# Expert tiles read back from a sorted table: late tiles ending at each expert's last row, and a reordered last attention and projection

## The edit

The padding stores go. Each region of the table now has 128 guard rows ahead of it, written once by one DMA, and the late tiles of an expert are anchored so that the last one ends at its last row; the first may reach back over rows that an early tile has done, so the seventeenth store waits for the first sixteen. The final counts come from the rank matmuls of the last group, and its places are found a pair of expert tiles earlier; the list of late tiles is worked out in steps amid the pairs and named after the same pair as before. GpSimd scatters both last groups ahead of all stores, and in the last group it normalises both halves of all tiles but the last, where VectorE did one half. Around the last tile's attention the order of expert pairs and projections changes. In the first and third step of every group the second half of a projection moves behind the fourth unit.

```diff
-            sp.wait_ge(pads_found, 1)
-            for e in range(EXPERTS // 2):
-                row = sp.value_load(pad_i[0:1, e:e + 1], min_val=0, max_val=EXPERTS * REGION - P)
-                sp.dma_start(table[bass.ds(row, P), :], pad_row[:]).then_inc(padded, 16)
+
             sp.wait_ge(tiles_found, 4)
-            sp.wait_ge(padded, 16 * EXPERTS)
-            sp.wait_ge(scattered, 16 * (TILES + 1))
+            sp.wait_ge(guarded, 16)
+            sp.wait_ge(scattered, 16 * TILES)
             for j in range(EARLY, FT):
                 rows_in(j)
...
+            sp.wait_ge(consts_made, 2)
+            sp.dma_start(table.ap().rearrange("(e r) c -> r e c", r=REGION)[0:P],
+                         pad_row[:].unsqueeze(1).to_broadcast([P, EXPERTS + 1, ROW])).then_inc(guarded, 16)
...
             def normalise(s, b2):
                 pool.wait_ge(inv_found, s + 1)
-                rows_of = soft[:, b2].rearrange("p j b k -> p (j b) k")
-                if s < TILES - TPG:
-                    nc.gpsimd.tensor_tensor(rows_of, rows_of, inv[:, b2].unsqueeze(2).to_broadcast([P, HEADS, SEQ]),
-                                            ALU.mult).then_inc(normed, 1)
-                else:
-
-                    even = rows_of[:, 0:PAIRS]
-                    nc.gpsimd.tensor_tensor(even, even, inv[:, b2, 0:PAIRS].unsqueeze(2).to_broadcast([P, PAIRS, SEQ]),
-                                            ALU.mult).then_inc(normed, 1)
+
+                n = HEADS if s < TILES - 1 else PAIRS
+                rows_of = soft[:, b2].rearrange("p j b k -> p (j b) k")[:, 0:n]
+                nc.gpsimd.tensor_tensor(rows_of, rows_of, inv[:, b2, 0:n].unsqueeze(2).to_broadcast([P, n, SEQ]),
+                                        ALU.mult).then_inc(normed, 1)
...
             def store(q):
+                if q == EARLY // 2:
+
+                    for b in range(EARLY):
+                        pool.wait_ge(stored[b], 16)
                 for n in of_pair(q):
                     j = 2 * q + n
                     pool.wait_ge(fout_done, j + 1)
...
             root_x2(last)
             scatter(last - 1, 1 - par)
-            store(0)
-            residual(last, par)
-            store(1)
             scatter(last, par)
-            for q in range(2, FPAIRS):
+            for q in range(FPAIRS):
                 store(q)
...
+                if g == GROUPS - 1:
+
+                    m = n + EXPERTS
+                    mm(to[:, n:m], ones_b[:], seen[:], start=True, stop=False)
+                    for t in range(TPG):
+                        last = mm(to[:, n:m], ones_b[:], onehot[:, t, :], start=False, stop=(t == TPG - 1))
+                last.then_inc(ranks_ready, 1)
...
                     next_unit(2)
-                    if valued:
+
+
+                    if valued and t % 2:
                         project(s - 2, t % 2, 1)
...
                     next_unit(3)
+                    if valued and t % 2 == 0:
+                        project(s - 2, t % 2, 1)
...
             s = TILES - 1
-            project(s - 1, 0, 0)
-            project(s - 1, 0, 1)
             pe.wait_ge(up_hi_in, 16)
             pe.wait_ge(up_rest, UP_PIECES)
             pe.wait_ge(pt_out, 2 * s)
             up(0, experts(0))
+            turn_rows(1)
+            project(s - 1, 0, 0)
             turn_probs(s, 1, 0)
-            turn_probs(s, 1, 1, S_BANK[1])
-            turn_rows(1)
-            pe.wait_ge(act_done, 2)
-            up(1, experts(1), lambda: attend_waits(s))
+            pe.wait_ge(o_out, 2 * s)
+            turn_probs(s, 1, 1, O_BANK[1])
+            project(s - 1, 0, 1)
+            turn_act(0, lambda: attend_waits(s))
             attend(s, TPG - 1, 1)
-            turn_act(0)
+            up(1, experts(1))
             turn_rows(2)
             project(s, 1, 0)
             project(s, 1, 1)
+            turn_normed(last - 1, 1 - par, T_BANK)
             e = experts(2)
             down(0, e)
-            turn_normed(last - 1, 1 - par, T_BANK)
             turn_act(1)
+            dots(last - 1, T_BANK)
             up(2, e)
-            dots(last - 1, T_BANK)
             for q in range(3, FPAIRS + 2):
 
-                if q == 4:
-                    pe.wait_ge(dots_taken, last)
-                    ranks(last - 1, T_BANK)
-                if q == 5:
-                    dots(last, T_BANK)
-                if q == 6:
-                    pe.wait_ge(dots_taken, GROUPS)
-                    ranks(last, T_BANK)
-                if q == 7:
-                    pe.wait_ge(ranks_taken, GROUPS)
-                    counts(GROUPS, T_BANK)
...
+                if q == 3:
+                    pe.wait_ge(dots_taken, last)
+                    ranks(last - 1, T_BANK)
+                if q == 5:
+                    pe.wait_ge(dots_taken, GROUPS)
+                    ranks(last, T_BANK)
                 if q < FPAIRS:
-                    up(q, e)
+                    up(q, e, (lambda: dots(last, T_BANK)) if q == 4 else None)
...
-                seq.then(v.tensor_reduce(chose[:], onehot[:].rearrange("p t e -> p e t"), AX_X, ALU.add))
-                seq.mark(v.tensor_tensor(seen[:], seen[:], chose[:], ALU.add))
+                if g < GROUPS - 1:
+                    seq.then(v.tensor_reduce(chose[:], onehot[:].rearrange("p t e -> p e t"), AX_X, ALU.add))
+                    seq.mark(v.tensor_tensor(seen[:], seen[:], chose[:], ALU.add))
+                else:
+                    seq.wait()
...
+            def early_strides():
+
+                seq.then(v.tensor_scalar(stride[:], ntile[:], -float(P), float(REGION), ALU.mult, ALU.add))
+
+            def late_strides(n_of):
+
+                seq.then(v.scalar_tensor_tensor(out=ahead[:, 0:EXPERTS], in0=ntile[:], scalar=-float(P), in1=n_of,
                                                 op0=ALU.mult, op1=ALU.add))
-                seq.then(v.tensor_reduce(cumul[:], upto_n[:], AX_X, ALU.add))
-
-            def spread_tiles(n):
+                seq.mark(v.tensor_scalar(late_row[:], early_row[:], ahead[:, 0:1], None, ALU.add))
+                seq.then(v.scalar_tensor_tensor(out=stride[:], in0=ahead[:, 1:], scalar=float(REGION), in1=n_of,
+                                                op0=ALU.add, op1=ALU.subtract))
...
                 results(q - 2)
-                if q == 4:
+                if q == 3:
                     places(last - 1, 1 - par)
                 if q == 5:
+                    places(last, par)
+                if q < FPAIRS:
+                    gated_acts(q)
+                if q == 3:
+                    v.tensor_tensor(rows[:, par, :, D:2 * D], x2[:, par], xl[:], ALU.add).then_inc(last_base_done, 1)
+                if q == 4:
                     add_norms(last)
                     choose(last)
+                    use_tiles(EARLY)
+                if q == 5:
+                    tiles_upto(of_each, 1, used[:])
+                    late_strides(of_each)
                 if q == 6:
-                    places(last, par)
+                    spread_tiles(LATE, late_row)
                 if q == 7:
-                    take_counts(2, T_BANK)
-                    place_pads()
-                    tiles_upto(1)
-                if q < FPAIRS:
-                    gated_acts(q)
-                if q == 7:
-                    spread_tiles(LATE)
                     name_tiles(EARLY, LATE)
```

More of the change, by code:

```diff
@@ L34 @@
 ID_AT = 2 * D
-REGION = TOKENS + P
+REGION = P + TOKENS
 NO_TOKEN = 1 << 20
@@ L144, in xattn_ffn @@
         dot = sb("dot", [P, TPG * EXPERTS])
-        rank = sb("rank", [P, TPG * EXPERTS])
+        rank = sb("rank", [P, (TPG + 1) * EXPERTS])
         dist = sb("dist", [P, TPG, EXPERTS])
@@ L160, in xattn_ffn @@
         ntile = sb("ntile", [P, EXPERTS])
-        used = sb("used", [P, EXPERTS + 1])
-        used_stride = sb("used_stride", [P, EXPERTS])
-        spent = sb("spent", [P, EXPERTS])
+        used = sb("used", [P, EXPERTS])
+        ahead = sb("ahead", [P, EXPERTS + 1])
         upto = sb("upto", [P, EXPERTS, EXPERTS])
@@ L171, in xattn_ffn @@
         tile_no = sb("tile_no", [P, LATE])
-        first_row = sb("first_row", [P, LATE])
+        early_row = sb("early_row", [P, LATE])
+        late_row = sb("late_row", [P, LATE])
         tile_e = sb("tile_e", [P, LATE])
@@ L179, in xattn_ffn @@
         spare_v = sb("spare_v", [P, 1])
-        spare_p = sb("spare_p", [P, 2])
+        spare_p = sb("spare_p", [P, 3])
         spare_s = sb("spare_s", [P, 1])
@@ L258, in xattn_ffn @@
         base_done = sem("base_done")
+        last_base_done = sem("last_base_done")
         xn_done = sem("xn_done")
@@ L271, in xattn_ffn @@
         counts_taken = sem("counts_taken")
-        pads_found = sem("pads_found")
-        padded = sem("padded")
+        guarded = sem("guarded")
         tiles_found = sem("tiles_found")
@@ L397, in _ @@
             sp.wait_ge(tiles_found, 2)
-            sp.wait_ge(scattered, 16 * (TPG * EARLY_GROUPS + 1))
```

(172 more changed lines are left out.)

15 lines of the change are left out of this document (4 added, 11 removed).

## The computation

```python
x = x + xattn(layernorm(x), ctx, ctx, Wq, Wk, Wv, Wo)   # 16 heads of 64
h = layernorm(x)
xn = rms_norm(h, scale)
ids = argmin(dist2(xn, centroids))                      # 8 centroids
for e in range(8):
    a, g = split(xn @ up_w[e])                          # 128 -> 2 x 256
    y = (a * silu(g)) @ down_w[e]                       # 256 -> 128
    out = where(ids == e, y, out)
x = x + out + h
```

## Baseline

| | before |
|---|---|
| median of 3 runs | 436.03 us (434.82 to 437.34) |
| profiled execution, time | 434.56 us |
| its span | 432.7 us |
| TensorE busy | 389.3 us (90%) |
| VectorE busy | 274.7 us (63%) |
| ScalarE busy | 245.1 us (57%) |
| GpSimd busy | 237.3 us (55%) |
| chain that ended last | TensorE 78%, VectorE 7%, ScalarE 5% |
| granted TensorE clock, mean | 0.976 of full speed |

### Profiler output for the unedited kernel

How to read it: one execution, slowest core, us unless ns; L and a number is a source line. 1 busy time by engine, 2 the same in 40 slices (tenths; PEclk the granted TensorE clock), 3 DMA queues, 4 the chain that set the end, 5 groups by cost and what they waited for, 6 DMA issues and landing times.

```text
span 432.7 us, 14509 instructions
## 1 busy us (share of the span) xinstructions
PE 389.3 (90%) x6016; PEld 322.5 (75%) x6016; DVE 274.7 (63%) x731; ACT 245.1 (57%) x516; POOL 237.3 (55%) x243
## 2 busy tenths in 40 slices
PE   8989999989999999999999999999988887179990
PEld 4667878878887788788888877888877776068870
DVE  3485676568657775876586668657787678325440
ACT  5647656665666566666666665666655553125550
POOL 4432226837683767486655837582415428756563
PEclk9999999999999999999999999999999999679996
DMA  8900101011110111011111001002404301565210
GB/s 266 334 28 26 35 19 50 27 52 52 51 52 26 53 50 52 26 62 41 52 63 38 11 19 53 2 27 83 164 11 118 78 9 64 175 157 156 81 33 6
DMA packets 23647, 29.21 MB, mean 67 GB/s; under 512 B 2803, under 2 KB 17653, under 8 KB 23456
## 3 DMA queue, kind: packets, MB, share of 16 engines
q1 hardware_dynamic: 19648, 21.00, 16.0%
q0 software_dynamic: 2832, 6.50, 4.4%
q10 hardware_dynamic: 1104, 0.79, 0.6%
HBM read 18.63 MB, written 10.11 MB: 66 GB/s over the span
## 4 chain that ended last, share of the span: by engine, by line
PE 78%; DVE 7%; ACT 5%; issue 3%; DMA 2%; POOL 2%; ACTq 1%; SPq 0%; POOLq 0%
PE bank L628 20%; PE bank L695 13%; PE bank L636 11%; PE bank L682 7%; PE bank L646 6%; PE bank L661 6%; PE bank L873 6%; PE bank L854 4%; PE bank L862 2%; PE bank L711 1%; ACT turned L993 1%; DVE x_lo L1206 1%; DVE total L1188 1%; POOL soft L519 1%; PE bank L703 1%
## 5 line engine op out<-in xcount | busy, mean ns | idle before, releaser
L514 POOL TENSOR_TENSOR soft<-soft,inv 128x1024 f32<-128x1024 f32 x28 | 53.3, 1903 | 77.1 <-DVE inv L1189 77.1
L980 ACT COPY qk<-bank 128x512 f32<-128x512 f32 x104 | 60.4, 583 | 33.0 <-PE bank L628 30.6
L695 PEld LDWEIGHTS bank<-wo_sb,attended 128*128 128x128 f32 x512 | 66.5, 191 | 7.8 <-ACT attended L998 2.0
L695 PE MATMUL bank<-wo_sb,attended 128*128 128x128 f32 x512 | 67.7, 275 | 1.6 <-ACT attended L998 1.6
L636 PE MATMUL bank<-rounded 128*128 128x512 f32 x192 | 61.9, 425 | 5.7 <-ACT dot L1003 1.6
L998 ACT COPY attended<-bank 128x512 f32<-128x512 f32 x64 | 34.4, 589 | 55.9 <-PE bank L682 55.9
L1182 DVE TENSOR_REDUCE top<-bank 128x8 f32<-128x512 f32 x64 | 43.8, 685 | 32.9 <-PE bank L646 32.8
L628 PE MATMUL bank<-rounded,parts 128*128 128x512 f32 x192 | 58.0, 416 | 1.5 <-ACT qk L980 1.2
L628 PE MATMUL bank<-x_hi,parts 128*128 128x512 f32 x128 | 53.2, 424 | 0.2 <-ACT qk L980 0.2
L586 POOL DMA_INDIRECT out<-qk x39 | 38.1, 976 | 21.4 <-DVE qk L1396 13.0
L1188 DVE TENSOR_REDUCE total<-soft 128x16 f32<-128x1024 f32 x32 | 38.9, 1215 | 17.0 <-ACT soft L989 16.9
(11 more groups left out here) (154 smaller groups left out, 667.0 us busy)
## 6 DMA issues: line engine op xcount, KB each, us to landing
qk<-sorted_rows SPq DMA_DIRECT2D x39, 130.0 KB, 2.1
ctxT<-ctx_t SPq DMA_DIRECT2D x8, 256.0 KB, 2.7
upw<-up_w SPq DMA_DIRECT2D x1, 2048.0 KB, 12.6
up_high<-fxT SPq DMA_DIRECT2D x8, 256.0 KB, 3.1
parts<-up_high SPq DMA_DIRECT2D x1, 2048.0 KB, 8.9
xin<-x SPq DMA_DIRECT2D x7, 256.0 KB, 2.9
xres<-x SPq DMA_DIRECT2D x7, 256.0 KB, 2.9
out<-qk POOLq DMA_INDIRECT x39, 2.3
```

What stands on the lines that cost most here:

```text
L514: nc.gpsimd.tensor_tensor(rows_of, rows_of, inv[:, b2].unsqueeze(2).to_broadcast([P, HEADS, SEQ]), ALU.mult).then_inc(normed, 1)
L695: last = mm(Y_BANK[:, 0:D], attended[:, b2, j, :], wo_sb[:, j, :], start=(j == 0), stop=(j == PAIRS - 1), skip_group_check=True)
L980: copy(qk[:, par, u, :], bank[:]).then_inc(unit_act_out, 1)
```

## Expected

TensorE, busy 90%, was taken to bound the main part; GpSimd's output stores hardly allowed more than a 9 us gain at the end. 436.0 less 9 or 10 gave about 426.5 us, range 421.5 to 431.0.

## On the chip

Change in run time: -1.2%.

The changed kernel takes 431.49 us (median of 4 runs, 430.19 to 431.88) against 436.68 us for the kernel before beside it: a ratio of 0.988, 95% interval 0.9836 to 0.9923. It is 5.2 us faster, about half of what was forecast. Its profiled execution took 431.34 us.

The account below looks back on a forecast made before the run.

Parts of the forecast that it names:

- moving half a projection inside a step of the attention part: In the main part, bound by TensorE at 90% busy, the move was counted at 0 to 1 us, either way.
- The way in which it might have ended slower: TensorE waits for ScalarE's copies, 0.8 us in 14 steps, and VectorE's late list keeps most of the wait: 439 us; slower 0.03.
- Padding off the path: Between sixteenth and seventeenth expert tile: without padding stores landing at about 377, and with earlier ranks and scatters, 8 of 10.9 us go.
- The list of late tiles as the next thing to wait for: After the eighth pair's gating: list named near 368.5 us, first late row near 371.5, TensorE there at about 369.
- Scatters ahead of the stores: On GpSimd: places ready near 360 us, last four scatters end near 365 instead of 372.3 and land 2 us later.
- GpSimd's stores as the limit: At the end: 39 stores, 1.28 us each, plus 1.5 us waiting; last starts at 415 us at the earliest, against 424.3.
- The more compact end of attention: In the last attention: the more compact order brings everything forward by 1 to 1.5 us more.

## Looking back

### Why the prediction was wrong

The direction was right, the size was not: 426.5 us was forecast, in a range of 421.5 to 431.0, and 431.49 came. The kernel became faster because the padding stores left the path to the late tiles; about half of that gain was lost again in the attention part, where moving half a projection opened a wait of 0.82 us in each of six groups.

**The step that failed: that moving half a projection inside a step of the attention part gives little, 0 to 1 us either way.** It rested on TensorE being busy 90% of the time. This is the main cause of the missing half of the gain. In the third step of a group, half a projection of 0.89 us lay on TensorE while GpSimd finished the normalised rows that TensorE transposes next; GpSimd was done 0.15 us ahead of need. Moved behind, it leaves TensorE waiting 0.82 us, in six groups. The step grew from 10.98 to 11.86 us. With the third step's projection alone put back, the changed kernel took 426.66 us instead of 431.49. With that move alone made in the kernel before, this took 442.40 us instead of 436.15, of which 5.4 us are the six steps. With the projection left in its new place and other matmuls put ahead of the transposition, it took 426.08 us, of which the six steps give 4.0 us. Matmuls were executed in the order in which the program had them, though there was other work ready. The Trainium skill, "TensorE: Matmul & The Clock Gate", section "Step-by-step: what each phase is for", says that only weight loads are pulled forward and "The MATMULs themselves stay in program order"; this trace agrees, with 0.82 us idle ahead of the transposition and the moved half started 1.85 us after the transposition began.

**The way in which it might have ended slower** named the right place and the wrong engine. It feared 0.8 us a step by ScalarE's copies in the first and third step of every group. The size was right for the third step, by GpSimd's rows; the first step gained 0.23 us.

**Padding off the path: right in its mechanism, and the main cause of the gain.** With the eight writes put back in time the changed kernel took 436.89 us, 5.4 us more. The wait for the first late tile fell from 10.9 to 4.4 us; about 8 us less had been forecast and 6.5 came.

**The list of late tiles as the next thing to wait for: right in kind, and the remaining wait is longer.** The list was expected near 368.5 us, with TensorE ready at 369 and the first row there at 371.5. VectorE wrote it from 372.6 us on; TensorE was ready at 371.8 and used the row at 376.25. Some 3.9 us of this lateness is the attention part's. From list to row took 3.6 us where 3.0 had been counted: 1.3 us to the first issue, then a load of over 2 us. With the third step's projection put back, the row was used at 371.32 us, almost as forecast. That is in part luck: the wait was still 4.6 us and not 2.5, and TensorE was ready at 366.8 us and not at 369. Naming the list a pair earlier in the changed kernel took the wait away and gave 426.47 us.

**Scatters ahead of the stores: not shown to be a part of the gain.** With four stores put back between them the kernel took 431.45 us. GpSimd had 3.75 us of idle time there, since the places were not yet found. That the ranks come a pair earlier, and that GpSimd no longer works on the residual between the scatters, was counted with it; neither was undone by itself.

**GpSimd's stores as the limit: wrong for this kernel.** The last store was forecast to start at 415 us at the earliest and started at 422.5. The forecast set its 415 us beside 424.3 in the kernel before, but that is the last store but one; the last started at 425.5. GpSimd's timeline of the kernel before and of the changed one:

```profile
425.54 0.97 POOL L586 DMA_INDIRECT out<-qk  x1 [0.30 <-issue]
```

```profile
414.15 0.98 POOL L602 DMA_INDIRECT out<-qk  x1 [0.94 <-DVE qk L1423]
...
422.51 0.98 POOL L602 DMA_INDIRECT out<-qk  x1 [0.30 <-issue]
```

In the last pairs GpSimd waits 0.94 us each for VectorE's results, which TensorE paces, so TensorE still set the end. Ahead of the seventeenth store GpSimd waits until the first sixteen have landed. The forecast's term for this, 1.5 us, came from no row; GpSimd stood 2.3 us there, and 3.0 us with the list named earlier. The Trainium skill, "DMA: Bandwidth & Descriptors", section "Anatomy of one DMA — SWDGE (gpsimd) path", puts a fixed cost of about 2.0 us on each transfer issued by GpSimd; the stores here took a median of 2.4 us to land, 2.1 at least, a little above it.

**The more compact end of attention: more than forecast.** 1 to 1.5 us had been counted. The last group became 1.83 us shorter and the early pairs 0.99 us.

### What to carry to other kernels

A busy share of 90% doesn't make an engine's order of work free. Before moving a piece of it, ask what the next instruction waits for and by how much that is early: here the margin was 0.15 us and the piece moved was 0.89 us, in six groups. Work on a full engine that lies ahead of another engine's result is a filler; if it has to move, put something else in its place.

Where a chain of several engines ends in a wait, take out what comes last and read what comes next to last: behind the padding stood the list of tiles, with 4.4 us of waiting left, and putting stores back between the scatters changed nothing that could be measured. Naming the list earlier and putting the projection back gave 5.0 and 4.8 us, each alone; no kernel with both was run.

### What the hardware showed that was not expected

Short waits among the early pairs were followed by a lower clock in this kernel. Busy time in stretches of the changed kernel (PE, PEld, DVE, ACT, POOL, then the granted clock, the DMA share and GB/s):

```profile
357.00:360.00 3.00, 1.70 (x22) 1.40 (x21) 2.48 (x13) 1.28 (x5) 0.58 (x1) 1.00 0.19 69
360.00:363.00 3.00, 2.56 (x11) 2.14 (x12) 1.79 (x9) 0.99 (x3) 1.21 (x3) 0.79 0.00 0
363.00:366.00 3.00, 2.96 (x14) 2.48 (x14) 2.18 (x11) 0.80 (x3) 2.39 (x3) 0.65 0.33 121
...
378.00:382.00 4.00, 3.65 (x15) 3.46 (x16) 1.01 (x3) 0.80 (x3) 3.00 (x4) 0.50 0.62 170
```

TensorE was busy 1.70 of 3 us from 357 to 360, and in the next six the clock was at 0.79 and 0.65 of full speed on average, between the levels of 2.4 and 1.2 GHz. In the kernel before, which had no such wait from 353 to 360, it was 1.00 from 357 to 363. But waits of this kind alone don't settle it. The kernel with the padding writes put back had nearly the same stretch and kept the full clock:

```profile
357.00:360.00 3.00, 1.87 (x24) 1.56 (x22) 2.31 (x13) 1.44 (x5) 0.77 (x1) 1.00 0.25 89
360.00:363.00 3.00, 2.40 (x15) 2.09 (x16) 2.02 (x9) 1.04 (x4) 1.18 (x2) 1.00 0.02 5
363.00:366.00 3.00, 1.54 (x11) 1.22 (x10) 2.12 (x11) 0.65 (x2) 2.26 (x3) 1.00 0.29 103
```

It gained nothing by it. The eighth pair's up matmuls ended 45.7 us after the last tile's scores in both kernels: from 345 to 366 TensorE waited 3.0 us in all in the changed kernel and 4.3 us in the one with the full clock.

Behind the hole the clock was at 0.50, the lower level, for 4 us: eight down matmuls took 2.07 us of the chain instead of 0.89, as they did in the kernel before, so a shorter hole did not save this ramp. They took 2.07 us even with the list named a pair earlier, where TensorE didn't wait for the late tiles but had idled 2.06 us ahead of the eighth pair's up matmuls. The Trainium skill, "TensorE: Matmul & The Clock Gate", section "What's actually happening", gives the same two levels.
